# Feeding a graph-attention kernel's turned operands by block DMAs and VectorE instead of TensorE transposes

## The chip, the cores and the metric

The kernel runs on one core of a Trainium2 chip. Its time is the device time of one execution, in microseconds (us). Before the change three runs gave a median of 905.05 us (904.9 to 905.12). The five engines of the core that matter here are TensorE (PE in the profile, with PEld for its weight loads), VectorE (DVE), ScalarE (ACT), GpSimd (POOL), and SyncE (SP), which only issues the DMAs.

## The reference

The input is x, 64 items of 128 tokens with 384 channels, and adj, 64 adjacency matrices of 128 by 128. Two layers of graph attention are applied, then x is added and the sum is normalized. All of it is float32.

```python
adj_tri = jnp.triu(adj, k=1)
diag_mask = jnp.triu(adj, k=0) - adj_tri
h = hidden_state
for l in range(L):
    m_left = jnp.einsum('bsh,oh->bso', h, W_left[l])
    m_right = jnp.einsum('bsh,oh->bso', h, W_right[l])
    u_left = jnp.einsum('bih,bjh->bij', h, m_left) / temper
    u_right = jnp.einsum('bih,bjh->bij', h, m_right) / temper
    u = u_left * adj_tri + u_left * diag_mask + u_right * jnp.swapaxes(adj_tri, 1, 2)
    delta_exp_u = jnp.exp(u) * adj
    attention = delta_exp_u / (jnp.sum(delta_exp_u, axis=2, keepdims=True) + 1e-10)
    h_lin = jnp.einsum('bsh,oh->bso', h, W_lin[l]) + b_lin[l]
    ctx = jnp.matmul(attention, h_lin)
    h = jax.nn.relu(_layer_norm(ctx, ln_a[l], ln_b[l]))
x = _layernorm(x + h)
```

The matrix products need h with its channels on the partitions, and the masks need adj turned, so both must be transposed somewhere.

## The kernel before

The 64 items are worked on in 16 groups of four. A unit is one layer of one group, so there are 32 units, and step k (from -1 to 32) works on unit k. Odd steps are layer 0 of group (k+1)/2, even steps from 2 on are layer 1 of group k/2-1, and step 0 is layer 0 of group 0. The two layers of different groups thus alternate. Each step also finishes the unit before it (scores masked, exponent, context, layer norm) and, in even steps, the final residual and norm of a group (`final_of`).

Every product is made of three float32r matmuls (`product3`, L282 to L284: high by high, high by low, low by high), so every operand exists as a high and a low part: ScalarE copies the high part out, VectorE subtracts it to get the low one. In a step TensorE runs `values` (ps_v, the products with W_lin, four of nine matmuls each), six `projection`s (ps_n, the products with W_left and W_right, nine matmuls 512 columns wide), four `context`s of the unit before (ps_c), and the `scores` (ps_u). Projection o waits for the low part of projection o-2 (`n_low`, L687), and the last scores of a step wait for the low part of projection 5.

Three kinds of transposes run on TensorE between these, four 128x128 matmuls against `ident` each:

- `transposes(c)` (L376) for the next unit: three blocks, from x_in if the next unit is layer 0 (that is in even steps and in step 0), from c_sb if it is layer 1 (odd steps). In most steps all three go through the one bank ps_t, so block c+1 waits until block c has been split. For x that is a wait for `h_split` on VectorE (`need(pe, dve_tlo, 3 * (k + 1) + c)`, L367). In the steps that `late` names (0, 1 and 30) they come at the end and use three banks.
- `adj_transposes` (L386), once for every group, in the layer-0 steps. ScalarE copies the result to adjT (`adj_copy`, L549) and GpSimd multiplies it by a triangle into the masks (L970).
- `wlin_transposes` (L292), once for each layer.

Nothing is scheduled by a planner: each engine has its own function `step(k)` and the order of its calls is the order on the engine. SyncE issues the loads in program order, each behind the wait that frees its buffer. At the start, `d_small` (the last four loads before layer 1's weights) is what GpSimd waits for before its first instruction of step 0 (`v_low(0)`, L942); `v_bias(2)` on VectorE (L681) waits for `v_low(0)`, and the first low part of a projection stands behind `v_bias(2)` on VectorE.

## Time and profile before

| What the page and the times show | Value |
|---|---|
| Median of the three timed runs | 905.05 us |
| The profiled execution, its own time | 905.63 us |
| Its span from first to last instruction | 903.8 us |
| Mean granted clock of TensorE | 0.986 of full speed |
| TensorE busy | 865.6 us, 96% |
| VectorE busy | 611.3 us, 68% |
| ScalarE busy | 406.9 us, 45% |
| GpSimd busy | 377.7 us, 42% |
| Share of the DMA engines for the hardware queue | 15.1% |
| Share of TensorE in the chain that ended last | 86% |

The busy time of an engine is the time in which at least one of its instructions ran, within the span. Between the span and the execution's own time lie 1.8 us. The chain that ended last is followed back from the last instruction, at every step to what released it. Steps 3 and 4 lie at about 93 to 120 us and 120 to 147 us in the trace, and are taken as the pattern for the odd and even steps.

### The profile page before, as it was taken

To read this page: it belongs to the slowest core of one execution; us is meant where nothing else is said; L and a number is where in the kernel's file an instruction comes from. 1 tells how busy PE (TensorE), PEld (TensorE's weight loads), DVE (VectorE), ACT (ScalarE), POOL (GpSimd) and SP (SyncE) were. 2 spreads that over 40 slices of the span, in tenths; PEclk is the share of its full clock that TensorE was granted. 3 is DMA by queue.
4 is the path that set the end of the run, shared out by engine and by line. 5 is a ranking of instruction groups with operands and counts; after the bars stand their busy time and mean duration, and the time that the engine had idled before them with its cause. 6 is when DMAs were issued, how large, how long until landed. Compare 5 with 4: busy or idle time off the path is not lost.

```text
span 903.8 us, 13622 instructions
## 1 busy us (share of the span) xinstructions
PE 865.6 (96%) x4898; PEld 782.3 (87%) x4898; DVE 611.3 (68%) x1344; ACT 406.9 (45%) x780; POOL 377.7 (42%) x409
## 2 busy tenths in 40 slices
PE   8999999999999999999999999999999999999980
PEld 7898989988899898989988899898889988899880
DVE  3546585776757668585776757668585776757767
ACT  3444444445444454544445444444444445444440
POOL 1223454423545244454423545343454423545234
PEclk9999999999999999999999999999999999999995
DMA  9201002030120302112030110302112020110001
GB/s 317 85 1 47 13 21 85 12 106 12 40 78 1 105 13 71 47 31 75 13 106 12 50 69 1 106 12 70 48 35 72 13 71 1 35 37 1 36 0 70
DMA packets 36449, 45.56 MB, mean 50 GB/s; under 512 B 1952, under 2 KB 36256, under 8 KB 36384
## 3 DMA queue, kind: packets, MB, share of 16 engines
q1 hardware_dynamic: 36384, 44.70, 15.1%
q8 instruction: 39, 0.64, 0.3%
q14 instruction: 26, 0.21, 0.1%
HBM read 32.12 MB, written 12.58 MB: 49 GB/s over the span
## 4 chain that ended last, share of the span: by engine, by line
PE 86%; DVE 8%; POOL 2%; ACT 2%; issue 1%; DMA 0%; POOLq 0%; DVEq 0%; ACTq 0%
PE ps_n L284 14%; PE ps_n L282 13%; PE ps_n L283 13%; PE ps_v L282 7%; PE ps_v L284 7%; PE ps_v L283 7%; PE ps_u L284 5%; PE ps_u L282 5%; PE ps_u L283 5%; PE ps_t L376 4%; PE ps_c L284 2%; PE ps_c L282 2%; PE ps_c L283 2%; DVE c_sb L745 1%; DVE hT_lo L781 1%
## 5 line engine op out<-in xcount | busy, mean ns | idle before, releaser
L687 DVE TENSOR_TENSOR n_lo<-ps_n,n_hi 128x512 fp32r<-128x512 f32 x192 | 132.5, 690 | 146.8 <-ACT n_hi L510 146.4
L510 ACT ACTIVATE n_hi<-ps_n 128x512 fp32r<-128x512 f32 x192 | 114.3, 595 | 215.9 <-PE ps_n L284 215.9
L942 POOL TENSOR_TENSOR v_lo<-vb,v_hi 128x384 fp32r<-128x384 f32 x128 | 132.7, 1037 | 186.3 <-ACT v_hi L498 170.2
L282 PE MATMUL ps_v<-wlinT_hi,hT_hi 128*128 128x384 f32 x384 | 129.8, 338 | 3.6 <-DVE wlinT_lo L646 1.9
L284 PE MATMUL ps_v<-wlinT_hi,hT_lo 128*128 128x384 f32 x384 | 129.5, 337 | 0.0
L283 PE MATMUL ps_v<-wlinT_lo,hT_hi 128*128 128x384 f32 x384 | 129.2, 336 | 0.0
L282 PE MATMUL ps_n<-hT_hi,wL_hi 128*128 128x512 f32 x288 | 117.6, 408 | 0.0
L282 PE MATMUL ps_n<-hT_hi,wR_hi 128*128 128x512 f32 x288 | 116.4, 404 | 0.0
L284 PE MATMUL ps_n<-hT_hi,wL_lo 128*128 128x512 f32 x288 | 113.9, 395 | 0.0
L953 POOL TENSOR_TENSOR std<-mv,half 128x4 f32<-128x4 f32 x32 | 32.4, 1012 | 194.3 <-DVE mv L702 194.3
L284 PE MATMUL ps_n<-hT_hi,wR_lo 128*128 128x512 f32 x288 | 113.0, 392 | 0.0
L283 PE MATMUL ps_n<-hT_lo,wL_hi 128*128 128x512 f32 x288 | 112.9, 392 | 0.0
L283 PE MATMUL ps_n<-hT_lo,wR_hi 128*128 128x512 f32 x288 | 112.3, 390 | 0.0
L282 PE MATMUL ps_u<-n_hi,hT_hi 128*128 128x256 f32 x384 | 108.9, 284 | 0.0
L284 PE MATMUL ps_u<-n_hi,hT_lo 128*128 128x256 f32 x384 | 108.6, 283 | 0.0
L283 PE MATMUL ps_u<-n_lo,hT_hi 128*128 128x256 f32 x384 | 108.5, 283 | 0.0
L681 DVE TENSOR_TENSOR vb<-ps_v,b_bc 128x384 f32<-128x384 f32 x128 | 70.7, 553 | 54.4 <-PE ps_v L284 50.8
L498 ACT ACTIVATE v_hi<-vb 128x384 fp32r<-128x384 f32 x128 | 66.7, 522 | 79.9 <-DVE vb L681 78.2
L668 DVE TENSOR_TENSOR um<-ps_u,mask 128x512 f32<-128x512 f32 x64 | 43.9, 686 | 61.5 <-PE ps_u L284 55.8
L282 PEld LDWEIGHTS ps_v<-wlinT_hi,hT_hi 128*128 128x128 f32 x384 | 72.8, 190 | 5.6 <-DVE vb L681 2.3
L283 PEld LDWEIGHTS ps_v<-wlinT_lo,hT_hi 128*128 128x128 f32 x384 | 72.8, 190 | 1.1
L282 PEld LDWEIGHTS ps_u<-n_hi,hT_hi 128*128 128x128 f32 x384 | 73.3, 191 | 0.2
(113 smaller groups left out, 1764.6 us busy)
## 6 DMA issues: line engine op xcount, KB each, us to landing
x_in<-in_x_dram SPq DMA_DIRECT2D x16, 768.0 KB, 4.4
out_dram<-y_out SPq DMA_DIRECT2D x15, 768.0 KB, 3.6
x_res<-in_x_dram SPq DMA_DIRECT2D x14, 768.0 KB, 4.3
adj_in<-in_adj_dram SPq DMA_DIRECT2D x16, 256.0 KB, 2.8
c_sb<-in_L_gnn_W_left_dram SPq DMA_DIRECT2D x2, 576.0 KB, 6.1
y_out<-in_L_gnn_W_right_dram SPq DMA_DIRECT2D x2, 576.0 KB, 6.6
out_dram<-y_out SPq DMA_DIRECT2D x2, 384.0 KB, 2.6
c_sb<-in_L_gnn_W_lin_dram SPq DMA_DIRECT2D x1, 576.0 KB, 5.5
```

Source lines behind the costliest of these rows:

```text
L282: nc.tensor.matmul(dst, s_hi, m_hi, start=first, stop=False)
L283: nc.tensor.matmul(dst, s_hi, m_lo, start=False, stop=False)
L284: return nc.tensor.matmul(dst, s_lo, m_hi, start=False, stop=last)
L376: last = nc.tensor.transpose(dst[:, q * P:(q + 1) * P], src[:, q, c * P:(c + 1) * P], ident[:, :])
L498: nc.scalar.activation(v_hi[n % 2][:, q, 0:H], vb[:, q % 2, :], ACT.Copy)\
L510: nc.scalar.activation(n_hi[:, ch, :, side, :], ps_n[o % 2][:, :].rearrange("p (q i) -> p q i", q=G), ACT.Copy).then_inc(act_nhi, 1)
L668: nc.vector.tensor_tensor(um[:, p].rearrange("p q s i -> p (q s i)"), ps_u[p][:, :], mask[g % 2][:, 2 * p:2 * p + 2].rearrange("p q s i -> ...
L681: nc.vector.tensor_tensor(vb[:, q % 2, :], ps_v[q % 2][:, 0:H], b_bc[:, layer_of(n), :], ALU.add).then_inc(dve_vb, 1)
L687: nc.vector.tensor_tensor(n_lo[:, ch, :, side, :], ps_n[o % 2][:, :].rearrange("p (q i) -> p q i", q=G), n_hi[:, ch, :, side, :].bitcast(F32),
L745: nc.vector.scalar_tensor_tensor(z, z, 0.0, x_of[:, q, :], ALU.max, ALU.add)\
L942: nc.gpsimd.tensor_tensor(v_lo[n % 2][:, q, 0:H], vb[:, q % 2, :], v_hi[n % 2][:, q, 0:H].bitcast(F32), ALU.subtract)\
L953: nc.gpsimd.tensor_tensor(std[:, :], mv[:, :, 1], half[:, :], ALU.pow)\
```

## The change

x of groups 1 to 15 comes by four DMAs, each to 32 partitions, in pieces of 96 channels (384 bytes): partition 32a+t holds tokens t, 32+t, ... and channels 96a to 96a+95. VectorE then turns 32x32 blocks in place (`x_turn`, one instruction of 128x512 for each third of the channels, read and written at a step of three words), after which partition p holds channels 3p, 3p+1 and 3p+2. adj, still loaded as before for the other triangle, is loaded a second time the same way, in pieces of 32 numbers (128 bytes), straight into adjT, and turned there by `adj_turn`. ScalarE and VectorE take the high and low parts of x from x_in rather than from PSUM. Since the channels now lie as 3p+c, layer 0's W_left and W_right are loaded as "(p c) h" and split with their columns regrouped, and W_lin of layer 0 and group 0's x (still turned by TensorE) are read at a step of three. x of the last two groups is loaded a second time, untouched, for the residual. Step 0 is no longer `late`.

```diff
@@ -38,7 +38,12 @@
+    x_blocks = x.rearrange("(g q) (b t) (a f) -> g a t (q b) f", q=G, t=32, a=A)
+    adj_blocks = adj.rearrange("(g q) (b t) (a f) -> g a t (q b) f", q=G, t=32, a=A)
```

```diff
-            return k < 2 or k == NU - 2
+            return k == 1 or k == NU - 2
+
+        def x_chunk(g, c):
+
+            return x_in[g % 2][:, :, :].rearrange("p q h -> p (q h)")\
+                .rearrange("p (n r c) -> p c n r", c=KC, r=32)[:, c]
...
+        def columns(w, layer, c):
+
+            if layer:
+                return w[:, c * P:(c + 1) * P]
+            return w.rearrange("p (m c) -> p c m", c=KC)[:, c]
...
             def load_w(i):
-                sp.dma_start(stage[i], w_src[i].rearrange("(c p) h -> p c h", p=P)).then_inc(d_w[i], 16)
+                rows = "(p c) h -> p c h" if i in (1, 2) else "(c p) h -> p c h"
+                sp.dma_start(stage[i], w_src[i].rearrange(rows, p=P)).then_inc(d_w[i], 16)
...
                 if g >= 2:
-                    need(sp, pe_t, 3 * (unit_of(g - 2, 0) + 1))
-                sp.dma_start(x_in[g % 2][:, :, :], x_g[g]).then_inc(d_x[g % 2], 16)
+                    need(sp, dve_tlo, 3 * (unit_of(g - 2, 0) + 1))
+                if g == 0:
+                    sp.dma_start(x_in[0][:, :, :], x_g[0]).then_inc(d_x[0], 16)
+                elif g >= NG:
+                    sp.dma_start(x_in[g % 2][:, :, :], x_g[g - 2]).then_inc(d_x[g % 2], 16)
+                else:
+                    to = x_in[g % 2][:, :, :].rearrange("p q h -> p (q h)").rearrange("p (n f) -> p n f", f=96)
+                    for a in range(A):
+                        sp.dma_start(to[32 * a:32 * a + 32], x_blocks[g, a]).then_inc(d_x[g % 2], 16)
...
+            def load_adj_blocks(g):
+                if g >= 2:
+                    need(sp, pool_e, 2 * unit_of(g - 2, 1) + 2)
+                to = adjT[g % 2][:, :, :].rearrange("p q i -> p (q i)").rearrange("p (n f) -> p n f", f=32)
+                for a in range(A):
+                    sp.dma_start(to[32 * a:32 * a + 32], adj_blocks[g, a]).then_inc(d_adjb[g % 2], 16)
```

```diff
             load_w(1)
             load_adj(0)
             load_w(2)
+            load_adj_blocks(0)
             sp.dma_start(b_bc[:, :, :], b_lin.rearrange("(o l) h -> o l h", o=1).to_broadcast([P, L, H]))\
                 .then_inc(d_bias, 16)
             load_x(1)
             load_w(3)
             load_adj(1)
+            load_adj_blocks(1)
             with nc.allow_non_contiguous_dma(reason="384 words, once"):
                 sp.dma_start(a0_col[:, :], ln_a[0].rearrange("(c p) -> p c", p=P)).then_inc(d_small, 16)
                 sp.dma_start(b0_col[:, :], ln_b[0].rearrange("(c p) -> p c", p=P)).then_inc(d_small, 16)
...
             for k in range(2, NU + 1):
                 if k % 2:
+                    if 2 <= (k + 1) // 2 < NG:
+                        load_adj_blocks((k + 1) // 2)
                     if (k + 1) // 2 + 2 < NG:
                         load_adj((k + 1) // 2 + 2)
                     continue
                 g = final_of(k)
                 if g is not None and g + 1 < NG - 2:
                     load_xres(g + 1)
-                if (k + 2) // 2 + 2 < NG:
+                if (k + 2) // 2 + 2 < NG + 2:
                     load_x((k + 2) // 2 + 2)
```

```diff
+                def x_transposes(c):
+
+                    if c == 0:
+                        pe.wait_ge(d_x[0], 16)
+                    for q in range(G):
+                        last = nc.tensor.transpose(t_bank[c][:, q * P:(q + 1) * P],
+                                                   columns(x_in[0][:, q, :], 0, c), ident[:, :])
+                    last.then_inc(pe_t, 1)
...
                     pe.wait_ge(dve_wlo, 3)
+                if k == 1:
+                    pe.wait_ge(dve_wlo, 8)
...
+                h_between = not late(k) and layer_of(k + 1) == 1
...
                 if late(k):
                     values(3)
-                elif layer == 0:
-                    adj_transposes()
                 projection(1)
                 if before:
                     context(1)
-                if not late(k):
+                if h_between:
                     transposes(0)
...
                 scores(2, (2,))
                 scores(1, (0, 1, 2))
-                if late(k) and layer == 0:
-                    adj_transposes()
                 scores(3, (0, 1, 2))
```

```diff
+                    g = group_of(k + 1)
                     if layer_of(k + 1) == 0:
-                        nc.scalar.activation(hT_hi[pb][:, c, :, :],
-                                             src[:, :].rearrange("p (q i) -> p q i", q=G), ACT.Copy)\
+                        need(act, dve_xt, 3 * (g - 1) + c + 1)
+                        need(act, pe_u, 2 * k)
+                        nc.scalar.activation(hi.rearrange("p (n r) -> p n r", r=32), x_chunk(g, c), ACT.Copy)\
                             .then_inc(act_thi, 1)
                         return
+                    src = t_bank[c] if late(k) else ps_t
+                    act.wait_ge(pe_t, 3 * (g + 1) + c + 1)
...
                     v_high(3)
-                elif layer_of(k) == 0:
-                    adj_copy()
...
-                    if layer_of(k) == 0:
-                        adj_copy()
                 else:
-                    normalize(2)
-                    normalize(3)
+                    if before:
+                        normalize(2)
+                        normalize(3)
                     v_high(3)
```

```diff
                     if layer_of(k + 1) == 0:
-                        src = t_bank[c] if late(k) or k < 0 else ps_t
-                        src = src[:, :].rearrange("p (q i) -> p q i", q=G)
                         need(dve, act_thi, high_parts(k + 1) + c + 1)
+                        if k < 0:
+                            src = t_bank[c][:, :].rearrange("p (q i) -> p q i", q=G)
+                        else:
+                            src = x_chunk(g, c)
+                            lo = hT_lo[pb][:, c, :, :].rearrange("p q i -> p (q i)")\
+                                .rearrange("p (n r) -> p n r", r=32)
+                            hi = hi.rearrange("p q i -> p (q i)").rearrange("p (n r) -> p n r", r=32)
+                            nc.vector.tensor_tensor(lo, src, hi.bitcast(F32), ALU.subtract)\
+                                .then_inc(dve_tlo, 1)
+                            return
...
+                def x_turn(g, c):
+
+                    if c == 0:
+                        dve.wait_ge(d_x[g % 2], x_loads(g))
+                    nc.vector.transpose(x_chunk(g, c), x_chunk(g, c)).then_inc(dve_xt, 1)
+
+                def adj_turn():
+                    g = group_of(k)
+                    dve.wait_ge(d_adjb[g % 2], 16 * A * (g // 2 + 1))
+                    a = adjT[g % 2][:, :, :].rearrange("p q i -> p (q i)")
+                    nc.vector.transpose(a, a).then_inc(dve_at, 1)
...
+                turned = group_of(k + 2) if k + 2 < NU and layer_of(k + 2) == 0 else None
                 if k == 0:
+                    turned = 1
...
                 if final is not None:
                     residual(2, final)
+                if turned is not None:
+                    x_turn(turned, 0)
                 n_low(1)
...
                     residual(3, final)
                     final_scalars(final)
+                if turned is not None:
+                    x_turn(turned, 1)
                 if not late(k):
                     h_split(0)
                 n_low(2)
...
                 if not late(k):
                     h_split(1)
+                if turned is not None:
+                    x_turn(turned, 2)
                 n_low(3)
...
+                if layer_of(k) == 0:
+                    adj_turn()
                 n_low(4)
-                if not late(k):
+                if not late(k) and before:
```

```diff
@@ -963,7 +1025,8 @@
-                    need(pool, act_at, g + 1)
+                    need(pool, dve_at, g + 1)
+                    need(pool, d_adj[g % 2], 16 * (g // 2 + 1))
...
-                elif layer_of(k) == 0:
-                    masks()
...
-                if late(k) and layer_of(k) == 0:
+                if layer_of(k) == 0:
                     masks()
```

On TensorE, in step 2 (an even step) around the first transposes of x; ps_c is the context of item 1, ps_n the third projection. Before:

```order
L283 MATMUL ps_c<-v_lo,e_hi 128x386
L284 MATMUL ps_c<-v_hi,e_lo 128x386
L376 MATMUL ps_t<-ident,x_in 128x128 x4
L282 MATMUL ps_n<-hT_hi,wL_hi 128x512
L283 MATMUL ps_n<-hT_lo,wL_hi 128x512
L284 MATMUL ps_n<-hT_hi,wL_lo 128x512
```

and now:

```order
L323 MATMUL ps_c<-v_lo,e_hi 128x386
L324 MATMUL ps_c<-v_hi,e_lo 128x386
L322 MATMUL ps_n<-hT_hi,wL_hi 128x512
L323 MATMUL ps_n<-hT_lo,wL_hi 128x512
L324 MATMUL ps_n<-hT_hi,wL_lo 128x512
L322 MATMUL ps_n<-hT_hi,wL_hi 128x512
```

The four transposes are gone and the projection follows the context directly; the same at two more places of each even step, and at one place of each odd step for adj.

On VectorE, in step 3 (an odd step), from the third low part of a projection (n_lo) to the fifth; hT_hi and hT_lo are the parts of the next unit's h, bn the statistics. Before:

```order
L687 TENSOR_TENSOR n_lo<-ps_n,n_hi 128x4x128
L694 BN_STATS bn<-c_sb 128x6
L777 CAST hT_hi<-h_full 128x512
L781 TENSOR_TENSOR hT_lo<-h_full,hT_hi 128x512
L687 TENSOR_TENSOR n_lo<-ps_n,n_hi 128x4x128
L694 BN_STATS bn<-c_sb 128x6
L699 TENSOR_SCALAR den<-c_sb 128x4
L702 BN_AGGR mv<-bn 128x2 x4
L781 TENSOR_TENSOR hT_lo<-h_full,hT_hi 128x512
L687 TENSOR_TENSOR n_lo<-ps_n,n_hi 128x4x128
```

and now:

```order
L718 TENSOR_TENSOR n_lo<-ps_n,n_hi 128x4x128
L725 BN_STATS bn<-c_sb 128x6
L816 CAST hT_hi<-h_full 128x512
L820 TENSOR_TENSOR hT_lo<-h_full,hT_hi 128x512
L827 STREAM_TRANSPOSE x_in<-x_in 128x512
L718 TENSOR_TENSOR n_lo<-ps_n,n_hi 128x4x128
L725 BN_STATS bn<-c_sb 128x6
L730 TENSOR_SCALAR den<-c_sb 128x4
L733 BN_AGGR mv<-bn 128x2 x4
L820 TENSOR_TENSOR hT_lo<-h_full,hT_hi 128x512
L833 STREAM_TRANSPOSE adjT<-adjT 128x512
L718 TENSOR_TENSOR n_lo<-ps_n,n_hi 128x4x128
```

A turn of x stands ahead of the fourth n_lo, and the turn of adj ahead of the fifth. Two more turns of x stand ahead of the second and third.

On SyncE at the start, from the first load of adj to what precedes the small loads. Before:

```order
L227 DMA adj_in<-in_adj_dram 128x4x128
L217 DMA y_out<-in_L_gnn_W_right_dram 128x3x384
L238 DMA b_bc<-in_L_gnn_b_lin_dram 128x768
L222 DMA x_in<-in_x_dram 128x4x384
L217 DMA x_res<-in_L_gnn_W_lin_dram 128x3x384
L227 DMA adj_in<-in_adj_dram 128x4x128
L244 DMA a_col<-in_L_gnn_ln_a_dram 128x3x1
```

and now:

```order
L256 DMA adj_in<-in_adj_dram 128x4x128
L239 DMA y_out<-in_L_gnn_W_right_dram 128x1152
L263 DMA adjT<-in_adj_dram 32x16x32 x4
L275 DMA b_bc<-in_L_gnn_b_lin_dram 128x768
L251 DMA x_in<-in_x_dram 32x16x96 x4
L239 DMA x_res<-in_L_gnn_W_lin_dram 128x3x384
L256 DMA adj_in<-in_adj_dram 128x4x128
L263 DMA adjT<-in_adj_dram 32x16x32 x4
L282 DMA a_col<-in_L_gnn_ln_a_dram 128x3x1
```

Eleven more DMAs stand ahead of the small loads a_col, b_col, a_bc and b_bc, four of them ahead of the bias of the values (the first b_bc).

## Rows read from the trace of the kernel before

**Rows 1.** The page, section 1: busy us (share of the span) xinstructions.

```profile
PE 865.6 (96%) x4898; PEld 782.3 (87%) x4898; DVE 611.3 (68%) x1344; ACT 406.9 (45%) x780; POOL 377.7 (42%) x409
```

**Rows 2.** TensorE's timeline, step 4: start us, us, engine line op xcount.

```profile
127.86 0.34 PE L284 MATMUL ps_c<-v_hi,e_lo 128*128 128x386 f32 x1
...
128.27 0.39 PE L283 MATMUL ps_n<-hT_lo,wR_hi 128*128 128x512 f32 x1
...
130.45 0.34 PE L284 MATMUL ps_c<-v_hi,e_lo 128*128 128x386 f32 x1
...
131.30 0.39 PE L283 MATMUL ps_n<-hT_lo,wL_hi 128*128 128x512 f32 x1
...
133.50 0.34 PE L284 MATMUL ps_c<-v_hi,e_lo 128*128 128x386 f32 x1
...
135.12 0.39 PE L283 MATMUL ps_n<-hT_lo,wR_hi 128*128 128x512 f32 x1
```

**Rows 3.** The waits: who waited for whom, us in total, times, longest us.

```profile
PE ps_t L376 <- DVE hT_lo L781: 7.2, 13, 0.6
```

**Rows 4.** TensorE's timeline, step 3, around the adjacency transposes.

```profile
100.95 0.34 PE L284 MATMUL ps_c<-v_hi,e_lo 128*128 128x386 f32 x1
...
101.80 0.39 PE L283 MATMUL ps_n<-hT_lo,wR_hi 128*128 128x512 f32 x1
```

**Rows 5.** TensorE's timeline, end of step 0 and first stall of step 1.

```profile
32.66 0.28 PE L284 MATMUL ps_u<-n_hi,hT_lo 128*128 128x256 f32 x1
...
34.38 0.28 PE L283 MATMUL ps_u<-n_lo,hT_hi 128*128 128x256 f32 x1
...
35.94 0.28 PE L284 MATMUL ps_u<-n_hi,hT_lo 128*128 128x256 f32 x1
...
37.35 0.28 PE L283 MATMUL ps_u<-n_lo,hT_hi 128*128 128x256 f32 x1
...
42.42 0.44 PE L282 MATMUL ps_v<-wlinT_hi,hT_hi 128*128 128x384 f32 x1 [0.83 <-DVE vb L681]
```

**Rows 6.** Groups of instructions: shapes xcount | busy us, mean ns | idle, releaser.

```profile
L687 DVE TENSOR_TENSOR n_lo<-ps_n,n_hi 128x512 fp32r<-128x512 f32 x192 | 132.5, 690 | 146.8 <-ACT n_hi L510 146.4
...
L777 DVE CAST hT_hi<-h_full 128x512 fp32r<-128x512 f32 x32 | 13.6, 427 | 0.3 <-ACT h_full L533 0.3
```

**Rows 7.** Windows, two stretches of steps 3 and 4: busy per engine, clock, DMA.

```profile
102.58:115.79 13.21, 13.21 (x69) 11.36 (x68) 8.94 (x23) 7.23 (x13) 3.41 (x3) 1.00 0.07 21
...
119.85:147.08 27.23, 26.68 (x152) 24.00 (x151) 21.65 (x49) 11.57 (x23) 12.80 (x14) 1.00 0.24 80
```

**Rows 8.** VectorE's and TensorE's timelines, end of step 3.

```profile
115.79 0.68 DVE L687 TENSOR_TENSOR n_lo<-ps_n,n_hi 128x512 fp32r<-128x512 f32 x1
...
117.85 0.28 PE L282 MATMUL ps_u<-n_hi,hT_hi 128*128 128x256 f32 x1
```

**Rows 9.** GpSimd's timeline, step 3: its second product with adjT.

```profile
98.74 0.73 POOL L929 TENSOR_TENSOR ex<-ex,adjT 128x256 f32<-128x256 f32 x1
```

**Rows 10.** Windows: one adj load alone, and part of the start.

```profile
106.00:108.00 2.00, 2.00 (x13) 1.79 (x12) 1.22 (x3) 1.11 (x3) 0.00 (x0) 1.00 0.44 131
...
11.00:15.00 4.00, 4.00 (x16) 4.00 (x15) 0.85 (x3) 1.33 (x2) 0.00 (x0) 0.57 1.01 356
```

**Rows 11.** Timelines of TensorE, GpSimd and VectorE at the start.

```profile
9.98 0.45 PE L282 MATMUL ps_v<-wlinT_hi,hT_hi 128*128 128x384 f32 x1 [1.92 <-DVE wlinT_lo L646]
...
18.44 0.33 PE L282 MATMUL ps_v<-wlinT_hi,hT_hi 128*128 128x384 f32 x1
...
20.02 0.39 PE L282 MATMUL ps_n<-hT_hi,wR_hi 128*128 128x512 f32 x1
...
22.11 0.39 PE L282 MATMUL ps_n<-hT_hi,wL_hi 128*128 128x512 f32 x1
...
18.36 1.84 POOL L942 TENSOR_TENSOR v_lo<-vb,v_hi 128x384 fp32r<-128x384 f32 x2 [15.96 <-DMA b_bc<-in_L_gnn_ln_b_dram]
...
21.11 0.69 DVE L687 TENSOR_TENSOR n_lo<-ps_n,n_hi 128x512 fp32r<-128x512 f32 x1 [1.08 <-ACT n_hi L510]
```

More of the change, by code:

```diff
@@ L117, in gnn_resnorm_kernel @@
         d_adj = [sem(f"d_adj{s}") for s in range(2)]
+        d_adjb = [sem(f"d_adjb{s}") for s in range(2)]
         d_xres = sem("d_xres")
@@ L343, in context @@
                                                      v_lo[pb][:, q, :]), True, True).then_inc(pe_c, 1)
+                def x_transposes(c):
[5 more added lines that the diff above has]
+                    last.then_inc(pe_t, 1)
                 def transposes(c):
                     g = group_of(k + 1)
-                    from_x = layer_of(k + 1) == 0
-                    src = x_in[g % 2] if from_x else c_sb[unit_of(g, 0) % 2]
-                    if c == 0 and from_x:
-                        need(pe, d_x[g % 2], 16 * (g // 2 + 1))
-                    if late(k) or k < 0:
-                        dst = t_bank[c]
+                    first = unit_of(g, 0)
+                    dst = t_bank[c] if late(k) else ps_t
+                    if late(k):
                         if c == 0:
-                            need(pe, act_at, (k + 1) // 2)
+                            need(pe, act_h, 3 * g)
                         if c == 1:
                             need(pe, act_c, 4 * k)
-                            if k == 0:
-                                pe.wait_ge(dve_wlo, 8)
                         if c == 2:
@@ L362, in transposes @@
                     else:
-                        dst = ps_t
+                        need(pe, act_h, 3 * g + c)
+                    for q in range(G):
                         if c == 0:
-                            need(pe, act_at, (k + 1) // 2 + (k % 2))
-                        elif from_x:
-                            need(pe, dve_tlo, 3 * (k + 1) + c)
-                        else:
-                            need(pe, act_h, 3 * g + c)
-                    for q in range(G):
-                        if c == 0 and not from_x:
                             if q < 2:
@@ L374, in transposes @@
                             else:
-                                need(pe, act_norm, 2 * unit_of(g, 0) + q - 1)
+                                need(pe, act_norm, 2 * first + q - 1)
                         last = nc.tensor.transpose(dst[:, q * P:(q + 1) * P],
-                                                   src[:, q, c * P:(c + 1) * P], ident[:, :])
+                                                   c_sb[first % 2][:, q, c * P:(c + 1) * P], ident[:, :])
                     last.then_inc(pe_t, 1)
-                def adj_transposes():
-                    g = group_of(k)
-                    need(pe, d_adj[g % 2], 16 * (g // 2 + 1))
-                    if late(k):
-                        need(pe, dve_tlo, 3 * (k + 1) + 1)
-                    for q in range(G):
-                        last = nc.tensor.transpose(ps_t[:, q * P:(q + 1) * P],
-                                                   adj_in[g % 2][:, q, :], ident[:, :])
-                    last.then_inc(pe_at, 1)
                 if k == -1:
                     for c in range(KC):
-                        transposes(c)
+                        x_transposes(c)
                     wlin_transposes(0, c_sb[0])
@@ L438, in step @@
                     context(3)
-                if not late(k):
+                if h_between:
                     transposes(2)
@@ L881, in step @@
                     normalize(1)
+                if layer_of(k) == 0:
+                    adj_turn()
                 n_low(4)
-                if not late(k):
+                if not late(k) and before:
                     layernorm_scalars()
```

36 lines of the change are left out of this document (22 added, 14 removed).

## The prediction

> **What bounds the kernel now.** I read the page's busy times first: TensorE runs 865.6 of 903.8 us, VectorE 611.3 [rows 1]. The waits come next, to see whether TensorE stops for anything in the steady part. It does at one place only, 13 times, before the second block of x transposes, because that block reuses ps_t and VectorE has not yet split the first [rows 3]. So the time is TensorE's own work, plus that stall, plus the start and the end. What leaves TensorE shortens the run one for one, as long as VectorE, which takes the turning over, still delivers in time. The timelines then give the prices.
>
> **Steady part, what goes from TensorE.** Without transposes the last context matmul of an item and the second projection matmul start 128.27 - 127.86 = 0.41 us apart. With one block of four transposes between them it is 131.30 - 130.45 = 0.85, so a block costs 0.44. With the block that stalls it is 135.12 - 133.50 = 1.62, so 1.21 [rows 2]. The adj block in the odd step costs 101.80 - 100.95 - 0.41 = 0.44 too [rows 4].
> - Even steps 4 to 28 (13 of them, those with the stall): 2 x 0.44 + 1.21 = 2.09, in all 27.2 us. Step 2 has no final norm on VectorE and no stall: 1.3.
> - adj in steps 3 to 29 (14 of them): 6.2. Step 1, where it stands between scores: about 0.4.
> - Step 0: the three x blocks sit between two score matmuls that are 34.38 - 32.66 = 1.72 apart; score matmuls start every 0.12 us (thirteen of them from 34.38 to 35.94), so without blocks it would be 0.24: 1.5. The adj block there, with its wait: 37.35 - 35.94 - 0.24 = 1.2 [rows 5].
>
> Together 37.8 us. The first wait of step 1 (0.83 us, VectorE's `v_bias` behind masks that came late because adj was transposed at the very end of step 0 [rows 5]) should go as well, since adj is now turned ahead of the fifth low part: 0.8.
>
> **What VectorE takes over.** Each odd step gets four turns of 128x512. No row shows a turn. The nearest are a 128x512 subtraction, 690 ns, and a 128x512 cast, 427 ns [rows 6]. A turn is no cast, and the subtraction is the commoner and slower of the two, so I take 690; the ends are 0.43 and 1.38, the double, since no row excludes that a turn reads a block before it writes it. In step 3, between the first projection's low part and the last one's, VectorE is busy 8.94 of 13.21 us [rows 7], so 4.27 are free, 3.83 once TensorE is 0.44 shorter, and the turns want 2.76. They are also spread one to each gap. The last low part starts at 115.79 and ends 0.68 later, while its consumer, the first score matmul on channels 256 up, starts at 117.85 [rows 8]: another 1.4 us of cover, 1.0 after the shortening. So at 690 ns the turns cost nothing. In even steps no turn is added, VectorE is busy 21.65 of 27.23 us [rows 7], and 2.09 us shorter leaves 3.5 idle. ScalarE loses the adj copies and reads x from SBUF instead of PSUM; it runs 7.23 of those 13.21 us [rows 7].
>
> **adj's second load** is issued in the same step in which it is needed. It waits for GpSimd's second product with adjT, at 98.74 + 0.73 = 99.5 [rows 9], and adj_turn stands ahead of the fifth low part, one projection before the last at 115.79. A projection is nine matmuls at 0.23, so about 2.1 us; with the turn itself and the low part that is a slot at about 112.6, 13.1 us after the issue. A load of adj alone keeps the DMA engines busy 0.44 of 2 us for 512 packets: 0.88 x 16 / 512 = 27.5 ns a packet and engine [rows 10]. Four times as many packets, 128 for each engine, take 3.5 us at that price. Hidden. Behind the waiting turn would stand n_low(4), and behind that the last projections' consumers. SyncE has nothing else to issue then: the store of the even step is out before. The masks move back on GpSimd, behind the turn, to about 117; step 4 starts its masked product at 119.85, the edge of a window in [rows 7], near but in time.
>
> **The start is where it costs.** TensorE's projection 2 waits for the first low part, that for `v_bias(2)`, that for `v_low(0)` on GpSimd, and that for the four small loads, which landed at 18.36. From there to the end of the low part are 21.11 + 0.69 - 18.36 = 3.4 us [rows 11]. Before, the fourth `values` ran ahead of projection 1 and covered this: projection 2 began at 22.11, unhindered. Now step 0 is not late, the fourth `values` (20.02 - 18.44 = 1.6 us) stands behind projection 5, and TensorE would like to begin projection 2 at 20.5. Even with unchanged loads it would wait until 21.8: 1.3 us.
>
> The small loads also come later. The queue is full all through this time: DMA share 1.01 at 356 GB/s [rows 10], so what is put ahead of them delays them. Ahead come two blocked adj loads and the blocked x of group 1. Lower bound, bytes alone: 0.52 MB / 356 GB/s = 1.5 us. Upper bound, 27.5 ns for every packet whatever its size: 2 x 3.5 for adj and 3.5 - 2.2 for x (0.79 MB takes 2.2 us in long rows), 8.3. Between: 22.3 bytes per ns and engine make 23 ns of a 512-byte packet and leave 4.5, so a 128-byte packet would take 10.3 to 27.5; I take the middle, 19, and 22 for 384 bytes (17.3 + 4.5). That makes 2 x 2.4 + 0.6 = 5.4 us.
>
> Then the clock. After a wait of 1.92 us at 9.98 [rows 11] the granted clock fell: its mean from 11 to 15 us is 0.57 [rows 10], with 1.2 GHz instead of 2.4 for most of it, which costs 4 x 0.43 = 1.7 us. The new wait of 1.3 + 5.4 = 6.7 us should bring the same: 1.7. Last, layer 1's W_lin transposes wait for `v_bias(3)`, which now stands on VectorE behind the last low part, behind the fourth `values`: about 1.0.
>
> Cost of the start: 1.3 + 5.4 + 1.7 + 1.0 = 9.4 us.
>
> A rule of the Trainium skill bears on this. DMA: Bandwidth & Descriptors, section Specifications, says that a transfer needs pieces of at least 512 bytes for full rate, and that below this the engine reads, modifies and writes. By it the packets of 128 and 384 bytes would go at least to the upper bound, and the forecast would be 2.9 us later. The smallest full packets in the rows are of 512 bytes, so no row here decides it.
>
> **The sum.** The profiled execution took 905.6 us (span 903.8 and 1.8 around it). 905.6 - 37.8 - 0.8 + 9.4 = 876.4. The median of the runs lies 0.6 below the profiled one, so 875.8; I say 876, some 29 us or 3.2% less.
>
> **The rivals.**
> 1. The turns of x are slow because they step by three words. For it: nothing before steps so, and the bounds above are open. At 1.38 us each the four want 5.5 of 3.8 free us. The overrun of 1.7 passes the cover of 1.0 by 0.7, with the gaps unevenly filled about 1.0 us a step: 14 us, 890. Against it: no row shows any engine slowed by layout. A rule of the Trainium skill speaks for this rival: SBUF - State Buffer, section Door 1, says that SBUF is read in lines of 16 bytes and wants two hits in each for full rate; three-word steps give four elements in three lines. No run here shows it yet.
> 2. The even step does not give back the stall. TensorE stalls there since VectorE, with the residual and statistics in front of its split, is late; with the transposes gone the same lateness could show at projection 4 or 5, which wait for low parts 2 and 3. On TensorE's clock projection 4 would begin about 0.4 us after low part 2 is done. If 0.8 us a step stays: 13 x 0.8 = 10, so 886. It asks for VectorE to be a little slower than now, for instance by reading both inputs of the split from SBUF.
> 3. Slower than before. One mechanism: the turn itself is much slower than an elementwise instruction. The step loses once 4t exceeds 3.83 + 1.0; all gains are gone when a pair of steps loses 29.2 / 14 = 2.1 us more, at t = (3.83 + 1.0 + 2.1) / 4 = 1.7 us. If each turn took four passes, 2.8 us, it would be 6.2 us a pair over the cover, 87 us in all: 963. Against it: no VectorE row of 512 elements is above 0.7 us.
> 4. The change does not do what it says, since a load lands late and VectorE waits instead. For that the 128-byte packets of adj would have to take 13.1 us / 128 = 102 ns, nearly four times what 512 bytes take. Then the gain goes to nothing at about 119 ns.
>
> **Chances.** My forecast 0.65 (its own range 868 to 884, mostly the start: 3.9 us less with the lower bound, 2.9 more with the upper, 1.7 for the clock, 4 for VectorE details). Rival 1 0.12, rival 2 0.14, rival 3 0.05, rival 4 and other ways to no change or a loss 0.04. The range that leaves two in ten out reaches rivals 1 and 2: 867 to 890. A measurement of this kernel tells 0.2%, about 1.8 us, from no change. Faster 0.92, same 0.02, slower 0.06.
>
> **What would show it.** In the profile after: L376's stall gone from the waits and no other TensorE wait in steps 3 to 29; a pair of steps 2.5 us shorter; a VectorE group of 61 turns at about 0.69 us each; GpSimd's first `v_lo` at about 23.8 and TensorE idle some 7 us before projection 2, with the clock down after it. Wrong would be shown by waits of TensorE for n_lo or hT_lo in every odd step (rival 1 or 3), by such waits in even steps alone (rival 2), or by VectorE waiting for a DMA (rival 4).

## The result and the profile after

The changed kernel takes 888.5 us (887.9 to 889.8, 4 runs) against 905.1 us: a ratio of 0.982, interval 0.980 to 0.984, 16.6 us less. Forecast were 876. So the gain is real, and 12.5 us of it are missing. The measured time lies outside the 868 to 884 that the forecast gave for its own mechanism, and inside the wider 867 to 890 only because that range was stretched for rivals 1 and 2.

The page after, section 1 and the queue of section 3, with the waits of TensorE and of its weight loads (who waited for whom: us in total, times, longest):

```profile
PE 848.2 (96%) x4654; PEld 758.4 (85%) x4654; DVE 655.4 (74%) x1405; ACT 412.0 (46%) x764; POOL 391.3 (44%) x409
...
q1 hardware_dynamic: 94736, 50.48, 21.3%
...
PE ps_n L322 <- DVE n_lo L718: 8.9, 1, 8.9
...
PEld ps_n L322 <- DVE n_lo L718: 12.2, 14, 9.3
PEld ps_c L322 <- POOL e_lo L997: 9.9, 27, 0.4
PEld ps_u L322 <- DVE n_lo L718: 3.6, 14, 0.3
```

TensorE has 244 matmuls fewer than in [rows 1], and VectorE 44 us more. The stall of [rows 3] is gone. What the reader should see is that others are there: one of 8.9 us at the start, and many small ones that appear only for the weight loads, 14 times for n_lo before scores and 27 times for e_lo before context. The kernel before has none of the last two kinds.

Where the missing time lies is read from one matmul that every step has, the first of `values(3)`, right behind the last projection. TensorE's timeline of the changed kernel, near the end of step 8 and of step 10, so that steps 9 and 10 lie between:

```profile
251.48 0.33 PE L322 MATMUL ps_v<-wlinT_hi,hT_hi 128*128 128x384 f32 x1
...
303.92 0.33 PE L322 MATMUL ps_v<-wlinT_hi,hT_hi 128*128 128x384 f32 x1
```

That is 52.44 us for this pair. In the kernel before the same matmuls stand at 250.33 and 304.46, 54.13 apart. From here on a pair is the mean of the 13 pairs from step 3 to step 28: 52.41 now and 54.13 before. The forecast wanted 2.53 less and got 1.72. That is 13 x 0.81 = 10.5 us missing. Step 1 starts at 48.62 instead of 38.30 (its first `values` matmul), 10.3 later where 6.7 was forecast: 3.6 more. Steps 1 and 2 give 1.5 more than forecast, what comes from step 29 on 0.5 less. 10.5 + 3.6 - 1.5 + 0.5 = 13.1, against the 13.2 between the profiled execution (887.8 + 1.8) and 876.4.

Two suspects stand in the VectorE, ScalarE and GpSimd rows. One is the layout: groups by form (line, engine, form xcount | busy us, mean ns).

```profile
L827 DVE STREAM_TRANSPOSE x_in<-x_in 128x512 f32<-128x512 f32 x45 | 39.4, 877 | 0.0
L833 DVE STREAM_TRANSPOSE adjT<-adjT 128x512 f32<-128x512 f32 x16 | 11.3, 705 | 0.0
...
L809 DVE TENSOR_TENSOR hT_lo<-x_in,hT_hi 128x512 fp32r<-128x512 f32 x45 | 37.4, 831 | 0.5 <-ACT hT_hi L564 0.3
L820 DVE TENSOR_TENSOR hT_lo<-h_full,hT_hi 128x512 fp32r<-128x512 f32 x48 | 33.0, 692 | 3.6 <-ACT hT_hi L579 2.5
```

The same turn takes 877 ns over x's three-word steps and 705 ns over adj's words in a row. The other is what GpSimd does while VectorE makes the layernorm's small values. GpSimd's and VectorE's timelines, end of step 9:

```profile
276.90 1.29 POOL L1033 TENSOR_TENSOR mask<-adjT,side_of 128x512 f32<-128x512 f32 x1 [0.48 <-DVE adjT L833]
278.15 1.29 POOL L1033 TENSOR_TENSOR mask<-adj_in,side_of 128x512 f32<-128x512 f32 x1
...
277.35 0.86 DVE L738 SCALAR_TENSOR_TENSOR den<-std,den 128x4 f32<-128x4 f32 x1
278.25 0.18 DVE L742 RECIPROCAL gain<-den 128x4 f32<-128x4 f32 x1
278.46 1.01 DVE L744 SCALAR_TENSOR_TENSOR shift<-mv,gain 128x4 f32<-128x4 f32 x1
```

In the kernel before its masks run some eleven us earlier in the step, and den and shift are short:

```profile
264.84 1.30 POOL L970 TENSOR_TENSOR mask<-adjT,side_of 128x512 f32<-128x512 f32 x1 [0.47 <-ACT adjT L549]
...
276.63 0.15 DVE L707 SCALAR_TENSOR_TENSOR den<-std,den 128x4 f32<-128x4 f32 x1
276.82 0.18 DVE L711 RECIPROCAL gain<-den 128x4 f32<-128x4 f32 x1
277.03 0.16 DVE L713 SCALAR_TENSOR_TENSOR shift<-mv,gain 128x4 f32<-128x4 f32 x1
```

In the changed kernel den ends at 278.21, as the first mask ends (278.19), and shift at 279.47, as the second does (279.44). Four elements for each partition do not need a microsecond, as the kernel before shows: they wait inside their own busy time. A rule of the Trainium skill says just this: SBUF — State Buffer, section Who interferes with whom, has VectorE and GpSimd share a pair of ports under an exclusive lock, which binds a VectorE instruction with two SBUF inputs against a GpSimd one that reads SBUF. The two ends above agree with it to 0.03 us.

The new turn of adj, which also stands ahead of den, is not what is late: counted from the mark above (251.48, and 250.33 before), den starts 0.43 us earlier than before, and shift ends 1.13 later.

From shift the delay can be followed: n_lo(5) is late and scores wait 0.3 us before 281.18; `v_bias(3)` is late, so GpSimd's v_lo comes at 283.28, the affines and `times_adj(0)` behind it (at 288.22) come late, and the next step's context waits for e_lo, 0.36 us before 291.01 and again before 293.81. The masks do not hold GpSimd itself back here: it has been idle for 3.83 us when that v_lo starts.

**Theory 1**: this meeting is the 0.81 us a pair. **Theory 2**: the three-word steps are. **For the start**: the blocked loads delay the small ones, the wait for them is 8.9 us, and the clock falls.

### The profile page after: what moved, and what is told of

Same layout as the page of the kernel before. It is cut to its first block, busy times and chain, and to the rows that moved or that the text cites. A ratio compares the mean times of both kernels' runs of the same rounds, so it can differ in the third digit from the quotient of the medians.

```text
span 887.8 us, 13301 instructions
## 1 busy us (share of the span) xinstructions
PE 848.2 (96%) x4654; PEld 758.4 (85%) x4654; DVE 655.4 (74%) x1405; ACT 412.0 (46%) x764; POOL 391.3 (44%) x409
## 4 chain that ended last, share of the span: by engine, by line
PE 81%; DVE 10%; ACT 4%; SPq 2%; issue 2%; DMA 1%; POOL 0%; POOLq 0%; DVEq 0%
PE ps_n L322 13%; PE ps_n L324 13%; PE ps_n L323 13%; PE ps_v L322 7%; PE ps_v L324 7%; PE ps_v L323 7%; PE ps_u L322 5%; PE ps_u L324 4%; PE ps_u L323 4%; PE ps_c L322 3%; PE ps_c L324 2%; PE ps_c L323 2%; DVE c_sb L758 2%; DVE shift L744 1%; PE ps_t L414 1%
## 5 line engine op out<-in xcount | busy, mean ns | idle before, releaser
L1004 POOL TENSOR_TENSOR v_lo<-vb,v_hi 128x384 fp32r<-128x384 f32 x128 | 127.3, 995 | 166.1 <-ACT v_hi L529 141.5
L1015 POOL TENSOR_TENSOR std<-mv,half 128x4 f32<-128x4 f32 x32 | 39.2, 1226 | 203.1 <-DVE mv L733 203.1
L322 PE MATMUL ps_n<-hT_hi,wR_hi 128*128 128x512 f32 x288 | 113.9, 396 | 0.0
L324 PEld LDWEIGHTS ps_u<-n_hi,hT_lo 128*128 128x128 f32 x384 | 73.4, 191 | 0.0
```

The lines of the kernel that those rows point to most:

```text
L322: nc.tensor.matmul(dst, s_hi, m_hi, start=first, stop=False)
L324: return nc.tensor.matmul(dst, s_lo, m_hi, start=False, stop=last)
L1004: nc.gpsimd.tensor_tensor(v_lo[n % 2][:, q, 0:H], vb[:, q % 2, :], v_hi[n % 2][:, q, 0:H].bitcast(F32), ALU.subtract)\
L1015: nc.gpsimd.tensor_tensor(std[:, :], mv[:, :, 1], half[:, :], ALU.pow)\
```

## The experiments

Every ratio beside a run is against the kernel before on the same chip; the changed kernel's is 0.982. What a run gains or loses against the changed kernel is the difference of the two ratios, in us, and sure to about 2 us.

### Masks early

```diff
+    if layer_of(k) == 0:
+        adj_turn()
     if turned is not None:
         x_turn(turned, 1)
...
-    if layer_of(k) == 0:
-        adj_turn()
     n_low(4)
...
+    if layer_of(k) == 0:
+        masks()
     if late(k):
         v_low(3)
...
     if before:
         power_std()
-    if layer_of(k) == 0:
-        masks()
```

The first two places are VectorE's, the others GpSimd's.

> The changed kernel, but VectorE turns adj ahead of x's second chunk, and GpSimd makes the two mask products right behind v_low(2), ahead of its powers, where the kernel before has them. Theory 1 (mask products beside VectorE's small layernorm instructions): in the changed kernel the masks run at 276.90 to 279.44 and stretch den from 0.15 to 0.86 us and shift from 0.16 to 1.01 us; v_bias(3), the affines, times_adj(0) and the first context products of the next step come late. Without the meeting these two are back near 0.15 us, the wait of PE for n_lo (0.3 us) and that for e_lo (0.4 us) go, so a pair of steps is 0.5 to 0.75 us shorter, times 14: 7 to 10 us off 888.5, that is 878 to 882. Theory 2 (what is missing is lost in instructions over x's and the weights' 12-byte steps): nothing here touches them, the time stays within 1 us of 888.5.

Measured: 885.2, ratio 0.977 (0.976 to 0.979), 4 us better than the changed kernel and not the 7 to 10. A pair takes 52.13. VectorE's and GpSimd's timelines, step 9:

```profile
268.73 1.30 POOL L1033 TENSOR_TENSOR mask<-adjT,side_of 128x512 f32<-128x512 f32 x1 [3.89 <-DVE adjT L833]
269.98 1.48 POOL L1033 TENSOR_TENSOR mask<-adj_in,side_of 128x512 f32<-128x512 f32 x1
...
268.58 0.84 DVE L827 STREAM_TRANSPOSE x_in<-x_in 128x512 f32<-128x512 f32 x1
269.32 0.99 DVE L816 CAST hT_hi<-h_full 128x512 fp32r<-128x512 f32 x1
270.35 1.67 DVE L820 TENSOR_TENSOR hT_lo<-h_full,hT_hi 128x512 fp32r<-128x512 f32 x1
...
277.92 0.16 DVE L738 SCALAR_TENSOR_TENSOR den<-std,den 128x4 f32<-128x4 f32 x1 [0.30 <-POOL std L1015]
```

den is back at 0.16 and shift too, but the masks now meet other victims: the cast of h_full takes 0.99 instead of 0.43, the split behind it 1.67 instead of 0.69, and n_lo behind both is late. From mark to mark the even step is 0.76 us shorter, and the odd one, which has the masks, 0.48 longer: TensorE's weight loads now wait for n_lo (0.6 us before 275.54, in projection 3), and the waits for e_lo are gone. The turn beside the first mask takes 0.84, as it does elsewhere. So this edit took the meeting away at one place and made it at another.

### x in runs of 32

```diff
-    .rearrange("p (n r c) -> p c n r", c=KC, r=32)[:, c]
+    .rearrange("p (n c r) -> p c n r", c=KC, r=32)[:, c]
```

> The changed kernel, but a chunk of x is 32 words in a row instead of every third word, so the turns, the fp32r copies and the subtractions of x go over contiguous words. Channels are then paired with other rows of the weights than they should be, so the output is another function of x; the instructions, their shapes and their order are the same. By both theories the turn falls from 877 ns to about the 705 ns of adj's turn, h_split from 831 to about 692, ScalarE's copy from 886 to about 632. Theory 2 (the strided forms are where the even steps' missing 0.5 us and the odd steps' 0.3 us go): pairs 0.5 to 0.8 us shorter, 877 to 882 in all. Theory 1 (they run in free time of VectorE and ScalarE; the masks are what is late): 0 to 0.15 us per pair, 886 to 888.5.

Measured: 887.3, ratio 0.980 (0.978 to 0.981), some 2 us better, which the two intervals leave open; a pair takes 52.27, 0.14 less. The groups by form:

```profile
L827 DVE STREAM_TRANSPOSE x_in<-x_in 128x512 f32<-128x512 f32 x45 | 31.4, 697 | 0.0
L809 DVE TENSOR_TENSOR hT_lo<-x_in,hT_hi 128x512 fp32r<-128x512 f32 x45 | 30.2, 672 | 0.0
```

The turn falls from 877 to 697 ns, the split from 831 to 672, ScalarE's copy from 886 to 624, so the three-word step does cost a quarter to two fifths. It is worth 0.14 us a pair. Theory 2 falls as the main cause.

### Turns of 32 columns

```diff
-    nc.vector.transpose(x_chunk(g, c), x_chunk(g, c))
+    nc.vector.transpose(x_chunk(g, c)[:, 0:1], x_chunk(g, c)[:, 0:1])
```

> The changed kernel with only the first 32 columns of each chunk of x turned (the rest stays as it lies, so the output is of other x); a turn then takes about 0.1 us instead of 0.88. It tells what VectorE's time for the turns costs on the path. Forecast: the turns run in VectorE's free time except where they push adj's turn, std and the masks later (0 to 0.4 us per pair): 883 to 888. A theory by which the turns themselves are the missing time (2.6 us of VectorE per pair, a third of it on the path) says 876 to 880.

Measured: 889.8, ratio 0.982 (0.981 to 0.984), the changed kernel's own, though above the 883 to 888 expected. The turn takes 219 ns instead of 877, VectorE is busy 28 us less (627.1 instead of 655.4), and nothing gets faster: the turns were hidden, as forecast. den keeps its mean of 488 ns here.

### Masks clear of VectorE's SBUF instructions

```diff
     if turned is not None:
         x_turn(turned, 1)
+        x_turn(turned, 2)
-    if not late(k):
+    if not late(k) and layer_of(k) == 1:
         h_split(0)
     n_low(2)
     if before:
         stats(2)
+    if not late(k) and layer_of(k) == 0:
+        h_split(0)
     if not late(k):
         h_split(1)
-    if turned is not None:
-        x_turn(turned, 2)
```

This is VectorE's part, on top of the edit of masks early.

> Masks early as in the second kernel of this study, but VectorE's order in those steps puts x's second and third turn right behind adj's, and the splits of h_full behind n_low(2) and the third bn_stats, so that the two mask products of GpSimd run beside turns, a PSUM read and bn_stats. With the masks early, a pair of steps got 0.29 us shorter than in the changed kernel, but VectorE's cast of 128x512 went from 0.43 to 0.99 us and the subtraction behind it from 0.69 to 1.67 us beside the masks, and PE waited 0.7 us for n_lo of projection 3. Theory 1 (GpSimd's products and VectorE's instructions that read and write SBUF alone stretch each other, turns, bn_stats and PSUM readers are not stretched): L820 is at 0.69 us again, the wait in projection 3 goes, pairs another 0.3 to 0.5 us shorter, 878 to 882. Rival: the later splits of h_full or the later turns now make the next step or PE wait, and what is gained at n_lo is lost there: 884 to 889.

Measured: 876.2, ratio 0.967 (0.966 to 0.969), 13 us better than the changed kernel and more than the 7 to 10 expected. GpSimd's and VectorE's timelines, step 9:

```profile
265.40 1.30 POOL L1034 TENSOR_TENSOR mask<-adjT,side_of 128x512 f32<-128x512 f32 x1 [3.91 <-DVE adjT L833]
266.66 1.31 POOL L1034 TENSOR_TENSOR mask<-adj_in,side_of 128x512 f32<-128x512 f32 x1
...
265.25 1.63 DVE L827 STREAM_TRANSPOSE x_in<-x_in 128x512 f32<-128x512 f32 x2
266.76 0.66 DVE L718 TENSOR_TENSOR n_lo<-ps_n,n_hi 128x512 fp32r<-128x512 f32 x1
267.33 0.56 DVE L725 BATCH_NORM_STATS2 bn<-c_sb 128x6 f32<-128x384 f32 x1
267.80 0.45 DVE L816 CAST hT_hi<-h_full 128x512 fp32r<-128x512 f32 x1
268.28 0.69 DVE L820 TENSOR_TENSOR hT_lo<-h_full,hT_hi 128x512 fp32r<-128x512 f32 x1
```

Beside the two masks stand two turns, a subtraction with PSUM as one input and a bn_stats. None of these is stretched. The cast starts 0.17 us before the second mask ends and takes 0.45. TensorE and its weight loads now wait neither for e_lo nor, after the one stall of the start, for n_lo. A pair takes 51.51 us: 2.62 less than before, where 2.53 was forecast.

### The order of the splits alone

The VectorE edit above, without that of masks early. Against the kernel above:

```diff
-    if layer_of(k) == 0:
-        adj_turn()
     if turned is not None:
         x_turn(turned, 1)
...
+    if layer_of(k) == 0:
+        adj_turn()
     n_low(4)
```

and on GpSimd `masks()` behind `power_std()` again.

> The changed kernel with only the second half of the edit that gave 876: VectorE's x turns come right behind one another and the splits of h_full behind n_low(2), but adj's turn and GpSimd's masks stay where the changed kernel has them, so the masks still meet den and shift. Theory 1 (the meeting of the masks with VectorE's small instructions is the loss, the order of the splits is worth nothing by itself): den and shift stay near 0.9 and 1.0 us, 887 to 889.5. Rival (it was the order of the splits that freed VectorE, and the masks' place counts little): 876 to 881.

Measured: 891.9, ratio 0.985 (0.983 to 0.986), 2.5 us worse than the changed kernel; both expected ranges lie below it, the nearer one theory 1's. A pair takes 52.56. The masks run at 277.57 and 278.83, and VectorE's timeline has:

```profile
277.88 1.01 DVE L738 SCALAR_TENSOR_TENSOR den<-std,den 128x4 f32<-128x4 f32 x1
...
279.14 1.00 DVE L744 SCALAR_TENSOR_TENSOR shift<-mv,gain 128x4 f32<-128x4 f32 x1
```

Here both are stretched in full. The order alone gives nothing, the earlier masks alone 4 us, both together 13. Masks early moves adj's turn as well; the next run moves the masks alone.

### Masks late in the kernel before

```diff
     if late(k):
         v_low(3)
-    elif layer_of(k) == 0:
-        masks()
...
     if before:
         power_std()
-    if late(k) and layer_of(k) == 0:
+    if layer_of(k) == 0:
         masks()
```

> The kernel before, unchanged but for one thing: GpSimd makes its two mask products behind its powers std and rstd, at the place where the changed kernel has them. Theory 1: they meet VectorE's small layernorm instructions as they do in the changed kernel (den from 0.15 to about 0.8 us), n_lo(5), v_bias(3) and the next step's context come later, and the kernel before gets slower by 0.3 to 0.75 us per pair of steps, 4 to 10 us: 909 to 915. Theory 2: the place of the masks is worth nothing, 905 within 1 us.

Measured: 917.0, ratio 1.013 (1.011 to 1.014), 11.1 us slower, where 4 to 10 were expected; a pair takes 54.99 instead of 54.13. The timelines, and TensorE's wait of [rows 3]:

```profile
278.56 1.30 POOL L970 TENSOR_TENSOR mask<-adjT,side_of 128x512 f32<-128x512 f32 x1
279.82 1.29 POOL L970 TENSOR_TENSOR mask<-adj_in,side_of 128x512 f32<-128x512 f32 x1
...
279.53 0.35 DVE L707 SCALAR_TENSOR_TENSOR den<-std,den 128x4 f32<-128x4 f32 x1
...
280.13 1.00 DVE L713 SCALAR_TENSOR_TENSOR shift<-mv,gain 128x4 f32<-128x4 f32 x1
...
PE ps_t L376 <- DVE hT_lo L781: 16.6, 13, 1.3
```

This is the loss with nothing else of the change in it. It shows as den and shift ending with the masks, and in the next step as the old stall grown from 7.2 to 16.6 us. The size, 0.86 a pair, is near the missing 0.81. TensorE loses it in another wait than in the changed kernel, so that the two sizes agree is in part luck; that the meeting costs time, with adj still turned by TensorE, is shown.

### Small loads first

```diff
     load_w(0)
     load_w(1)
-    load_adj(0)
     load_w(2)
-    load_adj_blocks(0)
     sp.dma_start(b_bc[:, :, :], b_lin...)
+    sp.dma_start(a0_col[:, :], ln_a[0]...)
+    sp.dma_start(b0_col[:, :], ln_b[0]...)
+    sp.dma_start(a1_bc[:, :], ln_a[1:2]...)
+    sp.dma_start(b1_bc[:, :], ln_b[1:2]...)
+    load_adj(0)
+    load_adj_blocks(0)
     load_x(1)
```

The four small loads are gone from their old place, behind `load_adj_blocks(1)`.

> The changed kernel, but the loads of b_lin and of the four small vectors are issued right behind layer 0's weights, ahead of adj(0), its blocks, x(1) and everything for group 1. My theory of the start: the small loads are late since the blocked loads of x(1) and adj(0), adj(1) stand ahead of them in the queue (first v_lo at 26.75 instead of 18.36, PE idle 8.9 us, then 1.2 GHz for 4 us). Then v_lo starts before 18.5, the stall of 8.9 us falls to under 3 and the clock isn't lowered behind it: 7 to 10 us off 888.5, 879 to 882. Rival: what is late at 26 is bound by bytes and descriptors as a whole and x(1) and the weights W_R(0), W_lin(1) behind take the small loads' place as the last: 0 to 3 us gained, 886 to 889.

Measured: 876.4, ratio 0.968 (0.967 to 0.969), 12.5 us better and more than the 7 to 10 expected. Windows of the changed kernel, 26 to 36 us, and of this one, 26 to 34 us (PE, PEld, DVE, ACT, POOL busy, granted clock, DMA share, GB/s). The changed kernel:

```profile
26.00:30.00 4.00, 0.00 (x0) 0.00 (x0) 1.07 (x2) 1.50 (x3) 2.78 (x3) 0.50 1.13 310
30.00:34.00 4.00, 3.76 (x9) 2.99 (x10) 3.04 (x5) 0.91 (x1) 0.05 (x1) 0.50 0.72 125
34.00:36.00 2.00, 2.00 (x8) 1.59 (x7) 0.79 (x2) 1.39 (x2) 0.00 (x0) 0.71 0.00 0
```

With the small loads first:

```profile
26.00:30.00 4.00, 4.00 (x20) 3.40 (x19) 3.13 (x5) 2.02 (x4) 0.96 (x1) 1.00 0.97 152
30.00:34.00 4.00, 3.26 (x26) 2.97 (x25) 2.27 (x5) 1.75 (x5) 1.58 (x2) 1.00 0.02 5
```

In this stretch there is no such wait and no fall of the clock: 0.50 is 1.2 GHz, behind the 8.9 us in which TensorE did nothing, and 1.00 is 2.4. In the changed kernel TensorE starts again at 30.24, and the lower clock costs it 3.76 x 0.50 + 2.00 x 0.29 = 2.5 us by these windows. With the wait of 8.9 that is 11.4, and step 1 starts 11.4 us earlier here (37.23 instead of 48.62). GpSimd's first v_lo is at 15.16.

### Only adj's blocked loads behind the small ones

```diff
     load_w(2)
-    load_adj_blocks(0)
...
     load_adj(1)
-    load_adj_blocks(1)
...
     sp.dma_start(b1_bc[:, :], ln_b[1:2]...)
+    load_adj_blocks(0)
+    load_adj_blocks(1)
```

> The changed kernel, but only the two blocked loads of adj (of groups 0 and 1) are issued behind the small loads; x(1)'s blocked load, the natural adj loads and the weights stay ahead. If the lateness of the small loads comes from adj's blocked loads (4 DMAs of 512 packets each, 4.6 us to issue for group 1 and about as much for group 0, of the 8.4 us): first v_lo at about 19 to 22, 879 to 882. If it comes as much from x(1)'s blocks and b_lin's own load behind them: first v_lo at 23 to 25, 884 to 887.

Measured: 881.6, ratio 0.974 (0.972 to 0.975), 7.6 us better. GpSimd's timeline of the changed kernel:

```profile
26.75 1.83 POOL L1004 TENSOR_TENSOR v_lo<-vb,v_hi 128x384 fp32r<-128x384 f32 x2 [24.35 <-DMA b_bc<-in_L_gnn_ln_b_dram]
```

and of this one:

```profile
19.54 1.81 POOL L1004 TENSOR_TENSOR v_lo<-vb,v_hi 128x384 fp32r<-128x384 f32 x2 [17.14 <-DMA b_bc<-in_L_gnn_ln_b_dram]
```

The two adj loads make 7.2 of the 8.4 us by which the small loads had got later ([rows 11] has 18.36), x's blocks the last 1.2. That is 3.6 us for an adj load, 128 packets of 128 bytes on each engine: 28 ns each. The delay is there already when the small loads are issued: SyncE comes to the first of them at 19.82 in the changed kernel and at 12.51 here, 7.3 earlier. Whether the DMA engines' work or the slow issuing sets the pace was not tried.

### Small loads first in the kernel before

```diff
     load_w(1)
-    load_adj(0)
     load_w(2)
     sp.dma_start(b_bc[:, :, :], b_lin...)
+    sp.dma_start(a0_col[:, :], ln_a[0]...)
...
+    sp.dma_start(b1_bc[:, :], ln_b[1:2]...)
+    load_adj(0)
     load_x(1)
```

Here too the small loads are gone from their old place.

> The kernel before with the loads of b_lin and of the four small vectors issued right behind layer 0's weights, ahead of adj(0). It tells whether the 12 us that this order gave the changed kernel repay a loss that the change made, or are a gain of their own. There PE had no wait over 0.9 us between 12 and 38 us, with the small loads landed at 18.4 us. By my theory of the start (the loss came with the blocked loads) the kernel before has nothing to gain: 904 to 906. If early small loads are worth something by themselves: 898 to 903.

Measured: 904.6, ratio 0.999 (0.998 to 1.000), 1 us. So the 12.5 us repay a loss that the change made.

### Both

The edits of masks early, masks clear and small loads first together, on the changed kernel.

> The kernel above with the small loads in front, as in the third kernel of this study: the two gains lie in different stretches (steps 1 to 29, and step 0). If they add: 888.5 less 12 less 7 to 10, that is 866 to 870. If the earlier start only moves a wait to where the masks of steps 0 and 1 fall: 870 to 875.

Measured: 865.5, ratio 0.955 (0.954 to 0.957), 40.4 us under the kernel before and 24 under the changed one. The two gains (13 and 12.5) add within what they are sure to; in the profiled spans they are 13.5 and 11.3 and together 25.0. This is the version to keep.

## Why the prediction was right in kind and too good in size

The sign and what leaves TensorE were right. The time was 12.5 us too good, by two mistakes that add up, 10.5 us from the masks and 3.6 from the start, and one wait overlooked that made up for a part.

That 888.5 lies in 867 to 890 is in part luck: that range was stretched for rivals 1 and 2, and the loss of neither is what happened.

- **What leaves TensorE.** 2.53 us a pair was right to 0.1, but only where the masks meet nothing (51.51). The working from [rows 2] holds.
- **The turns are hidden.** Right, though they take 877 and not 690 ns: with 219 ns the time is the same. Rival 1 had the right mechanism, a slower instruction over three-word steps, and too high a price: not 1.38 us but 0.88, inside the cover, with 2 us in all for turns, splits and copies. By the 16-byte lines of the Trainium skill (SBUF — State Buffer, section Door 1) such a step should not run at full rate, and the 877 against 697 ns agree.
- **adj's second load.** Right: issued at 263.05, needed at 276.12, nobody waits for it.
- **"The masks move back on GpSimd ... near but in time": the step that failed.** It asked when the masks are used, [rows 7], and not what VectorE does while they run. The forecast priced the move at nothing. The 13 pairs lack 10.5 us by it, all of which came back with the masks clear, and the kernel before pays 11.1 for the move alone. Rival 2 named a loss of about this size, 0.8 us in even steps, but by another mechanism, VectorE's residual and statistics ahead of its split. What is late in the even step is above all e_lo, twice by 0.36 us, from the meeting in the odd step; the n_lo that is 0.24 late before 299.69 is in time too once the masks are clear.
- **Steps 1 and 2** gave together 1.5 more than forecast. Most of it is a second wait of the kind that the forecast counted once, in step 2 of the kernel before. The changed kernel has neither of the two:

```profile
70.37 0.44 PE L282 MATMUL ps_v<-wlinT_hi,hT_hi 128*128 128x384 f32 x1 [0.83 <-DVE vb L681]
```

  Where the other 0.7 us come from stays open.
- **The start.** The chain was right (small loads, v_lo, vb, n_lo, projection 2), and the clock fell behind the wait as forecast; the DMA term and the clock's were mis-sized. I took the middle between two bounds, 5.4 us, and the upper bound, 8.3, was the measured 8.4: in the full queue of the start a packet put ahead costs about 28 ns, though it is a quarter of the 512 bytes from which the 27.5 were read. The wait was 8.9 where 6.7 was forecast, and the lower clock behind it cost 2.5 where 1.7 was forecast. The rule of the Trainium skill weighed in the forecast (DMA: Bandwidth & Descriptors, section Specifications: 512 bytes at least for full rate) would have given 2.9 of the 3 us that the DMA term lacks. The steady load below, with 12.9 ns for such a packet, does not reach that price.

## What to carry to other kernels

Before moving a GpSimd instruction over SBUF, list VectorE's instructions beside its new place: in these runs those with two SBUF inputs, and casts from SBUF to SBUF, waited for its end inside their own busy time, while turns, bn_stats and PSUM readers passed. Look for it in the profile as a tiny instruction whose duration has a long form that ends with GpSimd's. Loads in small packets belong behind every load that something early waits for, and where two bounds on their price are far apart, the one per packet was the right one here, with the queue full.

## What the runs showed of the hardware

- VectorE's turn of 128x512 fp32 in blocks of 32: 697 to 705 ns over words in a row, 877 over every third word. ScalarE's copy over every third word 886 ns against 624, VectorE's subtraction 831 against 672.
- The price of a small packet depends on what else is in the queue. At the start each packet of 128 bytes made what stood behind it 28 ns later. In a steady step the same load is alone:

```profile
263.00:268.50 5.50, 5.50 (x29) 4.72 (x28) 2.85 (x5) 3.41 (x7) 2.52 (x4) 1.00 0.30 49
...
263.05 2.09 SPq L263 DMA_DIRECT2D adjT<-in_adj_dram  x4
```

  0.30 x 5.5 us x 16 / 2048 packets = 12.9 ns of an engine each. The four issues take SyncE 2.09 us here and 4.58 at 15.20, in the full queue, where everything behind them is held up too.
- Around 10 us TensorE waits about 1.9 us for wlinT_lo in every run. The granted clock fell behind it in the kernel before, in the changed one and with the small loads first (0.50 from 12 to 14 us each time); it stayed at 1.00 from 10 to 14 us in the profiled executions of the other nine runs. The forecast took its price of a fall from this wait. At the forecast's price of 1.7 us for such a fall, the 1 us of small loads first in the kernel before may be no more than this; no run shows it.
